# A GNN and tree-FFN kernel: one-hots from bf16 operands spread by ScalarE, and the tree stage's first weight group as plain fp32 products

### What is the reference?

```python
x = x + gnn0(layernorm(x), edge_index, ...)      # segment_sum(x[src], dst) feeds an MLP with batch norms
x = x + ffn0(layernorm(x), gate_w, experts)      # routed experts
x = x + gnn1(layernorm(x), edge_weight, weight, src, dst)   # segment_sum(x[dst] * w, src) @ weight.T
x = x + ffn1(layernorm(x), rw, rb, w1, b1, w2, b2)          # the tree stage:
#   leaf_probs from sigmoids of x @ rw.T + rb (7 nodes, 8 leaves)
#   h = gelu(einsum("nd,edh->neh", x, w1) + b1)      e = 8, h = 2048
#   y = einsum("neh,ehd->ned", h, w2) + b2;  out = sum over e of y * leaf_probs
```

### What was edited?

In `phase_edges` ScalarE copies `rem` and the first two weight parts into bf16 arrays of full shape (`rem16`, `part16`), and VectorE's comparison and two of its three products read those instead of a value broadcast along the window; the comparison's other operand becomes a bf16 copy of the iota. The load of `i10f` gets a semaphore of its own, and x is loaded in five pieces. In `phase_tree` group 0's first layer is computed by plain fp32 matmuls from `f_xT` and raw w1, block by block, straight into PSUM and from there through Gelu; the form scheme starts at group 1. Second-layer work of the first pair now stands wholly behind group 1's first layer, and the node logits are moved later.

```diff
 def phase_edges
-        (wraw[:, :], ...), (i10f[:, :], g.consts_d[:, C_I10:C_Q]),
+        (wraw[:, :], ...),
...
+            sp.dma_start(i10f[:, :], g.consts_d[:, C_I10:C_Q]).then_inc(i10_loaded, 16)
...
-            v.wait_ge(loaded, 16 * len(loads))
-            s.mark(v.tensor_copy(g.i10[:, :], i10f[0:EB, :]))
             s.mark(v.memset(g.zeros[:, :], 0.0))
...
+            v.wait_ge(loaded, 16 * len(loads))
+            s.mark(v.tensor_copy(iota16[:, :], g.iota32[0:EB, :]))
...
-            s.then(v.tensor_tensor(d[:, :, 0, :], rem[:, :].unsqueeze(2).to_broadcast(shape),
-                                   g.iota32[0:EB, :].unsqueeze(1).to_broadcast(shape), ALU.is_equal))
-            weighted_rows(v, s.mark, 0, NB)
+            v.wait_ge(i10_loaded, 16)
+            s.mark(v.tensor_copy(g.i10[:, :], i10f[0:EB, :]))
+            v.wait_ge(rem_spread, 1)
+            s.then(v.tensor_tensor(d[:, :, 0, :], rem16[:, :, :],
+                                   iota16[:, :].unsqueeze(1).to_broadcast(shape), ALU.is_equal))
+            s.mark(v.tensor_tensor(d[:, :, 3, :], d[:, :, 0, :], parts[:, :, 2:3].to_broadcast(shape), ALU.mult))
+            for c in range(2):
+                v.wait_ge(part_spread, c + 1)
+                s.mark(v.tensor_tensor(d[:, :, 1 + c, :], d[:, :, 0, :], part16[:, c, :, :], ALU.mult))
...
+        @block.scalar
+        def _(a):
+            a.wait_ge(g.steps.semaphore, at.rem)
+            a.activation(rem16[:, :, :], rem[:, :].unsqueeze(2).to_broadcast(shape), ACT.Copy).then_inc(rem_spread, 1)
+            for c, made in enumerate((at.part0, at.part1)):
+                a.wait_ge(g.steps.semaphore, made)
+                a.activation(part16[:, c, :, :], parts[:, :, c:c + 1].to_broadcast(shape),
+                             ACT.Copy).then_inc(part_spread, 1)
 def phase_tree, TensorE
+            def plain(b, j):
+                lo, hi = TBLOCKS[b]
+                t.wait_ge(moved, -(-hi // TR))
+                for k in range(KD):
+                    ins = t.matmul(g.psum[:, PLAIN_BANK[b][j], 0:hi - lo], g.wplain[:, k, j * 128:(j + 1) * 128],
+                                   g.xf[:, k, lo:hi], start=k == 0, stop=k == KD - 1)
+                ins.then_inc(opened, 1)
...
+            turn(7); plain(0, 0); turn(8); ...; plain(0, 1); turn(9); ...; plain(1, 0); plain(1, 1)
+            logits(0); logits(1); ...; logits(2); plain(2, 0); plain(2, 1)
+            node_turn(0); node_turn(1); node_turn(2)         # each line of these with waits between, one call a line
-            for G in range(GROUPS):
+            for G in range(1, GROUPS):
 def phase_tree, SyncE
+            sp.dma_start(g.wplain[:, :, :], w1_d[0, :, :, 0:256]).then_inc(plain_in, 16)
+            load1(1); load1(2); load2(0)                     # load2(0) waits for the 6 plain products: wplain is raw2's place
 def phase_tree, ScalarE
+            def gelu_plain(b, j):
+                a.wait_ge(opened, 2 * b + j + 1)
+                a.activation(slot_of(hid, 0, b, j), g.psum[:, PLAIN_BANK[b][j], 0:width(b)], ACT.Gelu,
+                             bias=bias(0, j)).then_inc(active, 1)
...
+            gelu_plain(2, 0); gelu_plain(2, 1); branches(); high(0, 2, 0); high(0, 2, 1)   # behind the ten form_highs
 def phase_tree, VectorE, behind the x sums
+            node_logits(0); node_logits(1); node_logits(2)
             form_lows(3, "F4"); form_lows(4, "F13"); form_lows(5, "F12"); form_lows(6); form_lows(7, "F19")
-            (before: mix_t12(0) between lows 5 and 6; then group 0's ten other mixes)
+            low(0, 0, 0); low(0, 0, 1); mix_t12(1); form_lows(8); form_lows(9, "F2")
+            mix_t00(1) ... mix_o11(1), with low(0, 1, 0) and low(0, 1, 1) among them
+            w2_rest(0); low(0, 2, 0); low(0, 2, 1); low(1, 2, 0); low(1, 0, 0); low(1, 0, 1)
+            w2_rest(1); low(1, 1, 0); low(1, 2, 1); low(1, 1, 1); add_b2(0); add_y(0, 0); w_rest(2)
```

More of the change, by code:

```diff
@@ L199, in phase_edges @@
     i10f = room("i10f", [128, NC], F32)
+    iota16 = room("iota_bf16", [EB, WIN], BF16)
+    rem16 = room("rem_by_column", [EB, NB, WIN], BF16)
+    part16 = room("parts_by_column", [EB, 2, NB, WIN], BF16)
     at = Record()
     loaded = sem("e_loaded")
+    i10_loaded = sem("e_i10_loaded")
+    rem_spread = sem("e_rem_spread")
+    part_spread = sem("e_part_spread")
     later_loaded = sem("e_later_loaded")
@@ L208, in phase_edges @@
         (raw_i[:, 1, :], g.dst.rearrange("(q e) -> q e", q=EQ)),
-        (wraw[:, :], g.edge_weight.rearrange("(q e) -> q e", q=EQ)), (i10f[:, :], g.consts_d[:, C_I10:C_Q]),
+        (wraw[:, :], g.edge_weight.rearrange("(q e) -> q e", q=EQ)),
     ]
@@ L224, in phase_edges @@
     ]
[L226 to L230, removed]
+    shape = [EB, NB, WIN]
     with nc.Block() as block:
@@ L236, in _ @@
                 sp.dma_start(to, of).then_inc(loaded, 16)
+            sp.dma_start(i10f[:, :], g.consts_d[:, C_I10:C_Q]).then_inc(i10_loaded, 16)
             for to, of in later_loads:
                 sp.dma_start(to, of).then_inc(later_loaded, 16)
-            sp.dma_start(g.x_rows[:, :, :], g.x.rearrange("(t p) d -> p t d", p=TR)).then_inc(g.x_loaded, 16)
+            for i in range(0, NT, 2):
+                sp.dma_start(g.x_rows[:, i:i + 2, :],
+                             g.x[i * TR:(i + 2) * TR, :].rearrange("(t p) d -> p t d", p=TR)).then_inc(g.x_loaded, 16)
         @block.vector
@@ L264, in _ @@
             s.mark(v.tensor_copy(halves(g.key[:, 0:NB]), table[:, 0]))
-            s.mark(v.tensor_copy(halves(rem[:, :]), table[:, 1]))
+            at.rem = s.mark(v.tensor_copy(halves(rem[:, :]), table[:, 1]))
             s.then(v.tensor_copy(halves(wcol[:, :]), table[:, 2]))
-            s.then(v.tensor_copy(parts[:, :, 0], wcol[:, :]))
+            at.part0 = s.then(v.tensor_copy(parts[:, :, 0], wcol[:, :]))
             s.then(v.tensor_tensor(wres[:, :], wcol[:, :], parts[:, :, 0], ALU.subtract))
-            s.then(v.tensor_copy(parts[:, :, 1], wres[:, :]))
+            at.part1 = s.then(v.tensor_copy(parts[:, :, 1], wres[:, :]))
             s.then(v.tensor_tensor(wres2[:, :], wres[:, :], parts[:, :, 1], ALU.subtract))
@@ L365, in _ @@
             v.reg_mov(n, 1)
[L366 removed]
+            v.wait_ge(g.x_loaded, 16 * (NT // 2))
             bounds = group_bounds(v, regs[0], 0)
@@ L1584, in tree_buffers @@
     g.raw1 = room("w1_raw", [128, KD, 256], F32)
+    raw2_at = room.next
     g.raw2 = room("w2_raw", [128, 2, D], F32)
-    even = weight_forms(room, 0)
+    g.wplain = Room(nc, raw2_at)("w1_plain", [128, KD, 256], F32)
+    odd = weight_forms(room, 1)
     g.whi, g.wlo, g.wsum = zip(even, odd)
@@ L1618, in phase_tree @@
     x_sum = sem("f_x_sum")
+    plain_in = sem("f_plain_in")
+    opened = sem("f_opened")
     x_hi = sem("f_x_hi")
@@ L1662, in phase_tree @@
                  17: U12, 2: U13, 1: U15, 8: U15, 13: H0K2, 14: H0K0, 4: H0K3, 6: H1K0}
-    LOGIT_BANK = (2, 3, 0)
-    NODE_BANK = 1
+    LOGIT_BANK = (0, 7, 4)
+    NODE_BANK = 3
+    PLAIN_BANK = ((4, 3), (1, 2), (5, 6))
     Y_BANKS = 4
@@ L1670, in made @@
     def made(G, which):
-        return len(PRODUCTS) * G + PRODUCTS[which]
+        return len(PRODUCTS) * (G - 1) + PRODUCTS[which]
     def copies(G, which):
-        return len(COPIES) * G + COPIES[which]
+        return len(COPIES) * (G - 1) + COPIES[which]
     def summed(G, which):
-        return len(MIXES) * G + MIXES[which]
+        return len(MIXES) * (G - 1) + MIXES[which]
     def w_summed(n, which):
-        return len(WSUMS) * n + WSUMS[which]
+        return len(WSUMS) * (n - 1) + WSUMS[which]
     def y_count(Q, i):
@@ L1686, in activated @@
     def activated(G, b, j):
-        return 6 * G + ACTIVE_AT[b, j]
+        return 6 * G + (ACTIVE_AT[b, j] if G else 2 * b + j + 1)
     def cut(G, b, j):
-        return 6 * G + CUT_AT[b, j]
+        return 6 * G + (CUT_AT[b, j] if G else 2 * b + j + 1)
     def slot_of(of, G, b, j):
@@ L1706, in tile_blocks, with wait_group_made @@
         return [b for b, (lo, hi) in enumerate(TBLOCKS) if lo < (i + 1) * TR and hi > i * TR]
+    def wait_group_made(eng, G):
+        if G == 0:
+            eng.wait_ge(opened, 6)
+        elif G > 0:
+            eng.wait_ge(product, made(G, "A6"))
     def wait_block_free(eng, G, b):
@@ L1739, in load1 @@
                 e, p = divmod(n, 8)
-                if n:
-                    sp.wait_ge(w_lo, 3 * (n - 1) + 2)
+                if n > 1:
+                    sp.wait_ge(w_lo, 3 * (n - 2) + 2)
                     sp.wait_ge(w_sum, w_summed(n - 1, "U13"))
@@ L1748, in load2 @@
                     sp.wait_ge(w2_lo, n)
+                else:
+                    sp.wait_ge(opened, 6)
                 sp.dma_start(raw2[:, :, :], w2_d[e, :, 2 * p:2 * p + 2, :]).then_inc(w2_in, 16)
-            load1(0)
+            sp.dma_start(g.wplain[:, :, :], w1_d[0, :, :, 0:256]).then_inc(plain_in, 16)
+            load1(1)
+            load1(2)
             load2(0)
-            load1(1)
```

(155 more changed lines are left out.)

36 lines of the change are left out of this document (8 added, 28 removed).

### What does the profiler show before the change?

How to read it: one execution, slowest core, us unless ns; L and a number is a source line. 1 busy time by engine, 2 the same in 40 slices (tenths; PEclk the granted TensorE clock), 3 DMA queues, 4 the chain that set the end, 5 groups by cost and what they waited for, 6 DMA issues and landing times.

```text
span 2309.0 us, 32827 instructions
## 1 busy us (share of the span) xinstructions
PE 2171.3 (94%) x11871; PEld 1906.3 (83%) x11871; DVE 1606.3 (70%) x2619; ACT 1059.3 (46%) x1862; POOL 634.5 (27%) x1081
## 2 busy tenths in 40 slices
PE   3997998597979999999999999999999999999998
PEld 3887996467858888888888888888888888888887
DVE  7996355736487776777777667777776777777665
ACT  0335334344354544545554444554544455554443
POOL 0554000011133233223322322243233223323320
PEclk9999999598989999999999999999999999999999
DMA  2000201151001111111111111111111111111111
GB/s 71 3 2 1 73 1 64 65 173 45 28 23 37 46 51 37 37 49 48 37 38 59 38 37 37 60 37 37 46 51 37 38 58 39 37 39 58 37 37 54
DMA packets 70701, 102.00 MB, mean 44 GB/s; under 512 B 5519, under 2 KB 40927, under 8 KB 70543
## 3 DMA queue, kind: packets, MB, share of 16 engines
q1 hardware_dynamic: 67243, 94.20, 12.8%
q0 software_dynamic: 3040, 5.19, 0.7%
q10 hardware_dynamic: 260, 0.51, 0.1%
HBM read 92.14 MB, written 7.74 MB: 43 GB/s over the span
## 4 chain that ended last, share of the span: by engine, by line
PE 72%; DVE 1%; ACT 1%; issue 0%; DVEq 0%; ACTq 0%
PE psum L528 24%; PE psum L529 24%; PE psum L530 24%; DVE x_forms L2224 0%; DVE x_parts L2224 0%; ACT w_forms_hi L1845 0%; PE psum L1972 0%; DVE x_forms_lo L2235 0%; ACT x_forms_hi_late L1834 0%; DVE node_z L2219 0%; ACT f_rows L522 0%; DVE x_rows L2244 0%; DVE stats L486 0%; ACT L1922 0%; DVE x_forms L2228 0%
## 5 line engine op out<-in xcount | busy, mean ns | idle before, releaser
L530 PE MATMUL psum<-w_hi,hidden_lo 128*125 128x512 f32 x1280 | 505.2, 395 | 0.0
L529 PE MATMUL psum<-w_lo,hidden_hi 128*125 128x512 f32 x1280 | 504.8, 394 | 0.0
L528 PE MATMUL psum<-w_hi,hidden_hi 128*125 128x512 f32 x1280 | 504.6, 394 | 0.0
L529 PE MATMUL psum<-x_forms_lo,w_forms_hi 128*128 128x418 f32 x1280 | 453.6, 354 | 0.0
L1782 POOL TENSOR_TENSOR w_forms<-w_raw 128x128 f32<-128x128 f32 x192 | 107.0, 585 | 1159.1 <-PE psum L530 597.7
L2212 DVE SCALAR_TENSOR_TENSOR x_rows<-psum,leaf_by_token,x_rows 125x512 f32<-125x512 f32 x320 | 233.8, 747 | 258.3 <-PE psum L530 258.3
L1895 ACT ACTIVATE hidden<-psum 128x418 f32<-128x418 f32 (+1 forms) x320 | 164.5, 514 | 487.9 <-PE psum L530 485.3
L530 PEld LDWEIGHTS psum<-w_hi,hidden_lo 128*125 128x125 f32 x1280 | 237.1, 185 | 60.0
L528 PEld LDWEIGHTS psum<-w_hi,hidden_hi 128*125 128x125 f32 x1280 | 237.1, 185 | 56.6 <-issue 0.5
L529 PEld LDWEIGHTS psum<-w_lo,hidden_hi 128*125 128x125 f32 x1280 | 237.3, 185 | 55.1
L2185 DVE TENSOR_TENSOR hidden_lo<-hidden,hidden_hi 128x418 fp32r<-128x418 f32 (+1 forms) x384 | 256.5, 693 | 21.8 <-ACT hidden_hi L1917 21.8
(11 more groups left out here) (346 smaller groups left out, 3511.5 us busy)
## 6 DMA issues: line engine op xcount, KB each, us to landing
w_raw<-in_w SPq DMA_DIRECT2D x128, 512.0 KB, 3.9
expert_raw<-in_experts SPq DMA_DIRECT2D x8, 1024.0 KB, 5.6
expert_results_d<-expert_results SPq DMA_DIRECT2D x16, 160.0 KB, 4.8
x_rows<-in_x SPq DMA_DIRECT2D x1, 2500.0 KB
c_rows_d<-c_rows SPq DMA_DIRECT2D x10, 250.0 KB
W_raw<-in_gnn_W SPq DMA_DIRECT2D x4, 512.0 KB, 4.1
W_raw<-in_gnn_W SPq DMA_DIRECT2D x1, 2048.0 KB, 9.5
b_by_token<-in_b SPq DMA_DIRECT2D x8, 256.0 KB, 3.9
```

What stands on the lines that cost most here:

```text
L528: t.matmul(out, stat[0], mov[0], start=start, stop=False, skip_group_check=again)
L529: t.matmul(out, stat[0], mov[1], start=False, stop=False, skip_group_check=again)
L530: return t.matmul(out, stat[1], mov[0], start=False, stop=stop, skip_group_check=again)
```

### How fast was the old version?

| | us |
|---|---|
| time, median of 3 (2310.22 to 2312.9) | 2311.4 |
| the profiled execution's own time | 2310.99 |
| span of that execution | 2309.0 |
| busy over the span: PE / DVE / ACT / POOL | 2171.3 / 1606.3 / 1059.3 / 634.5 |
| 32 to 36 us: PE busy, DVE busy, of 4.0 | 0.00, 4.00 |
| 8 to 32 us: DMA, then none until 40 | 67 to 128 GB/s |
| 662.4 to 671.4: PE busy, granted clock, DVE busy, of 9.0 | 3.94, 0.69, 8.73 |
| 671.4 to 685.3: PE busy, granted clock, DVE busy, of 13.9 | 12.92, 0.72, 12.79 |
| 687.3 to 699.4: PE busy, granted clock, of 12.1 | 12.10, 1.00 |

### What happened to the run time?

The kernel now needs 0.87% less time.

| | before | after |
|---|---|---|
| time, median, us | 2311.72 (2310.22 to 2312.9) | 2291.78 (2290.14 to 2293.31) |
| ratio | 1 | 0.9913, 95% interval 0.9899 to 0.9927 |
| profiled execution: time, span, us | 2310.99, 2309.0 | 2290.14, 2288.2 |
| PE / DVE / ACT busy, us | 2171.3 / 1606.3 / 1059.3 | 2168.5 / 1587.5 / 1068.2 |

One figure of the description ahead of the prediction has to be set right: the tree stage has 64 groups, 8 for each of the 8 experts, so 32 pairs and not 32 groups.

The account below looks back on a forecast made before the run. The prediction took TensorE as the bound, waiting for VectorE at two places. It summed 2311.4 - 8.5 (one-hots) - 4.5 (group 0) = 2298.4 and predicted 2298.5 us, range 2293 to 2304.

Parts of the forecast that it names:

- The earlier start of the edge work: Edge preparation: not waiting for i10f and moving its 0.83 us cast into a gap gives about 1 us, less some 0.5.
- Group 1's first layer: Tree stage: starts near 674 us instead of 685 and ends near 690, against about 697 without second-layer work.
- the later pairs of groups: Tree stage from group 2 on: the prediction names no gain or loss there.
- The one-hots: Edge preparation on VectorE, four passes over 5120 elements taking 21.8 us: 8.5 us saved in all.
- The three passes: VectorE's one-hot passes on two packed bf16 sources: each halves to 2.7 us, saving 8.2 us in all.
- hand-overs: Edge preparation: some 0.5 us lost, taken off the gain of about 1 us from i10f.
- Group 0 as plain products: Start of tree stage: six plain fp32 products cost about 18 us from near 645, while VectorE makes forms; 4.5 us gained.
- The step of group 1's start: Tree stage: after plain products, turns, logits and waits, group 1 starts near 674 us instead of 685.
- the stall of 5.05 us on the first mix: Tree stage: TensorE's stall in group 0's form products, which group 1 was to inherit.
- late low halves: Tree stage: form lows made late, which group 1 was to inherit, its first layer ending near 690 us.
- The wait for w2: Tree stage: the second layer waits some 3 us for w2, whose loads and cuts come late.

### Why was the prediction wrong?

The direction and both mechanisms were right, the size was too small: 13.0 us forecast, 19.9 measured. Three terms failed. The earlier start of the edge work was put at 0.5 us and gave 2.3. Group 1's first layer was put at some 16 us and took 12.8. And the later pairs of groups, put at nothing, gave 2.7.

**The main cause of the 19.9 us** is work placed better at two points where TensorE waited for VectorE. With the changes to the edge preparation alone the kernel took 2301.2 us against 2310.9, 9.7 us less; with those to the tree stage alone 2301.9, 9.1 us less. By its trace the tree part has two sources: the stretch around group 0 took 71.6 us instead of 77.2, 5.6 less, and the later pairs of groups 3.5 less in this run, 2.7 in the full change, which is the memory place of buffers and not work placed better. The rest, some 2 of the 19.9 us, no run ties to a cause; executions of the kernel before alone lie between 2310.2 and 2312.9.

**The one-hots, forecast 8.5.** That packed bf16 operands halve a pass was assumed as 5.5 to 2.7 us, and it measured 2.8. The Trainium skill, VectorE: DVE Perf Modes, What auto-detection actually checks, says that the engine takes its two-elements mode if every tensor is 16-bit with step 1 or -1. The trace agrees: the one product that kept a broadcast operand of bf16 still took 5.49 us. The three passes gave 8.0 us, where 8.2 were forecast. The mis-sized term is the earlier start. It was put at about 1 us, less 0.5 for hand-overs; the first work on the edges began 3.1 us earlier (6.12 instead of 9.23), because the wait for `i10f` had lasted to 7.96 where the edges were there at 6.03, and the memsets moved in front of the wait. The cast of `i10f` took 0.7 us of that back, since it now stands just before the comparison, which began 2.3 us earlier. There was no hand-over to pay: ScalarE's first spread ended at 14.0 and VectorE was done with the cast at 14.4; without the cast it would have waited some 0.4 us. (The prediction's own terms, 8.2 + 1 - 0.5, add up to 8.7 and not 8.5.)

**Group 0 as plain products, forecast 4.5.** The step of group 1's start was nearly right: 31.0 us after the seventh turn (TensorE's seventh transpose of ten at this boundary), and 32.7 in two other executions of this code, where I had 32.3 (674 less 641.7). The step that failed is that group 1 would inherit the stall of 5.05 us on the first mix (VectorE's first combining add) and the late low halves, and end its first layer near 690, 48.3 us after the seventh turn, which gave it some 16 us. It took 12.8 in all three, of which 0.69 was stall, and ended 43.8 us after the turn, 45.5 in the other two: VectorE and ScalarE had finished most of the forms behind the plain products. The wait for w2 (the second layer's weights), put at 3 us, was 2.6. (697 less 690, less 3, is 4 and not 4.5.) The stretch from the seventh turn to group 2 shrank from 77.2 to 69.0 us in the execution profiled; in the two others, with low clock in parts, it took 71.6 and 71.9 (in the latter the set of buffers for group 2 was also freed later). So against the 4.5 forecast stand 8.2 us at full clock and 5.4 to 5.6 without, and 2.6 us of the 8.2 are luck with the clock.

**What made this gain.** The part that every execution shows is work of TensorE in time that it could not use, not the clock. With 13 idle matmuls in the old kernel's gaps the clock rose from 0.87 to 0.96 over the stretch, group 0's first layer took 22.8 us as against 22.7, and the kernel stayed at 2312.2 us against 2310.9. With only a quarter of each plain product in the new kernel the clock fell to 0.90, and it still became faster, 2287.6 us, with 66.7 us instead of 69.0 in that stretch. What paced the old group 0 was the making of the forms: with VectorE's low halves cut to 16 of 418 columns the old kernel took 2308.8 against 2311.5, the stall on the first mix fell from 5.05 to 3.40 us, and VectorE in its turn waited 3.20 us for ScalarE, whose part is read from that trace alone. The plain products cost 17.6 us of TensorE where a group's form products cost 12.1 at full clock, but they need only x and raw w1, so they run while forms are made. Once forms exist, a faster clock counts: group 1's first layer took 12.8 us at full clock and 15.1 with it partly low.

**What the prediction didn't have at all** is 2.7 us in the unchanged part. The full diff, though not the summary ahead of the prediction, exchanges the memory places of the two sets of w1's form buffers, and a pair of later groups takes 50.82 us instead of 50.91. With the places alone put back from group 2 on, pairs took 50.91 us and the kernel 2294.1, 2.3 us more than with the exchange and inside the range of 2293 to 2304.

### What carries over to other kernels?

- Where an engine waits for operands in a prepared form, work that can be done from raw operands costs less there than it lasts, even at one and a half times its price elsewhere. Judge it by what the other engines are doing in that time; here 5.6 to 7.2 of 13 us of it lay on the path.
- A low clock beside a stall is not yet a cost: fill the gap with idle matmuls and see whether the end moves. Here it did not move.
- Follow the first wait of a kernel to the load that ends it; the term that I sized carelessly was a wait for a load that the next steps did not need.
- Compare the period of the part that a change leaves alone. Here it had moved by 0.09 us a pair, 2.7 us in all, through an exchange of two buffers' places that looked like no change.

### What did the runs show of the hardware that I had not expected?

- The place of buffers in SBUF changes TensorE's pace slightly. In five traces with the old arrangement a pair of groups took 50.89 to 50.92 us, in three with the new one 50.79 to 50.82, always as the mean of 30 pairs. In the medians the first 12 second-layer matmuls of an even group take 2.82 against 2.78 us, and the long run of them at a pair's end 19.49 against 19.45. Which accesses meet there was not tried and stays open.
- ScalarE spreads a value over 5120 bf16 elements in 4.45 to 4.47 us, whether the source is fp32 or bf16, about 0.87 ns an element.
- A plain fp32 product with 128 output partitions takes the same 2.98 us a block of four matmuls as the one with 7.
- The same new tree stage met the low clock in other places from one kernel to the next: its stretch had a granted clock of 1.00, 0.95 and 0.95 in three kernels and a length of 69.0, 71.6 and 71.9 us.
